# First attention: scores product behind P V, rows of the next tile turned ahead of the query-key product, output work of VectorE behind the statistics

### Which function is being tuned?

```python
h = _modulate(_layernorm(x), shift_msa, scale_msa)
x = x + gate_msa[:, None, :] * _attention(h, padding_mask, qkv_w, qkv_b, proj_w, proj_b)

def _attention(x, padding_mask, qkv_w, qkv_b, proj_w, proj_b):
    ...
    attn = jnp.einsum('bhnd,bhmd->bhnm', q, k) * scale
    mask = padding_mask[:, None, :] & padding_mask[:, :, None]
    attn = jnp.where(mask[:, None, :, :], attn, -1000000000.0)
    attn = jax.nn.softmax(attn, axis=-1)
    out = jnp.einsum('bhnm,bhmd->bhnd', attn, v)
    out = out.transpose(0, 2, 1, 3).reshape(b, n, cdim)
    return out @ proj_w.T + proj_b
```

### What does the change do?

On TensorE the scores product of tile i-2 moves from behind the turning of rows to directly behind P V; the turning of the second half of the probabilities follows it, then the turning of the rows of tile i+3, and the key or query product comes after these instead of before. On VectorE the low part of the turned output and the normalized output move from the head of the step to behind the layer statistics, directly ahead of the masking of the scores. No instruction and no wait is added or taken away.

```diff
--- before.py
+++ after.py
@@ -528,20 +528,6 @@
                 if isinstance(i, int) and i == 5:
                     dve.wait_ge(s["vb_mm"], 1)
                     nc.vector.tensor_tensor(pbB[:, :], b_pj[:, 0:D], g.pb0, ALU.add).then_inc(s["pb"], 1)
-                if has(-6):
-                    dve.wait_ge(s["o_hi"], i - 5)
-                    nc.vector.tensor_tensor(o_lo[:, :, :], b_pj[:, D:2 * D].rearrange("p (c q) -> p c q", c=DC),
-                                            o_hi[:, :, :].bitcast(F32), ALU.subtract).then_inc(s["o_lo"], 1)
-                if has(-5):
-                    dve.wait_ge(s["o"], i - 4)
-                    heads = b_o[:, 0:H * HV].rearrange("p (h d) -> p h d", d=HV)
-                    nc.vector.reciprocal(rs[:, :], heads[:, :, HD0]).then_inc(s["recip"], 1)
-                    dve.wait_ge(s["recip"], i - 4)
-                    if has(-6):
-                        dve.wait_ge(s["oT"], i - 5)
-                    nc.vector.tensor_tensor(o_sb[:, :].rearrange("p (h d) -> p h d", h=H), heads[:, :, 0:HD0],
-                                            rs[:, :].unsqueeze(2).to_broadcast([P, H, HD0]), ALU.mult)\
-                        .then_inc(s["normed"], 1)
                 if has(2):
                     at = slice(turn % 2 * P, (turn % 2 + 1) * P)
                     dve.wait_ge(s["hT"], i + 3)
@@ -581,6 +567,20 @@
                     tables(2 * FIRST, len(jobs))
                     dve.wait_ge(s["gate_mm"], 1)
                     nc.vector.tensor_tensor(gates[:, :], b_o[:, :], gbias, ALU.add).then_inc(s["gate_out"], 1)
+                if has(-6):
+                    dve.wait_ge(s["o_hi"], i - 5)
+                    nc.vector.tensor_tensor(o_lo[:, :, :], b_pj[:, D:2 * D].rearrange("p (c q) -> p c q", c=DC),
+                                            o_hi[:, :, :].bitcast(F32), ALU.subtract).then_inc(s["o_lo"], 1)
+                if has(-5):
+                    dve.wait_ge(s["o"], i - 4)
+                    heads = b_o[:, 0:H * HV].rearrange("p (h d) -> p h d", d=HV)
+                    nc.vector.reciprocal(rs[:, :], heads[:, :, HD0]).then_inc(s["recip"], 1)
+                    dve.wait_ge(s["recip"], i - 4)
+                    if has(-6):
+                        dve.wait_ge(s["oT"], i - 5)
+                    nc.vector.tensor_tensor(o_sb[:, :].rearrange("p (h d) -> p h d", h=H), heads[:, :, 0:HD0],
+                                            rs[:, :].unsqueeze(2).to_broadcast([P, H, HD0]), ALU.mult)\
+                        .then_inc(s["normed"], 1)
                 if has(-2):
                     dve.wait_ge(s["s"], i - 1)
                     scores = b_s[:, :].rearrange("p (h k) -> p h k", h=H)
@@ -733,31 +733,6 @@
                                                     PT[:, (turn - 5) % 2, j, toks],
                                                     g.vm[:, (turn - 5) % VB, b, j, :], start=True, stop=True)
                     last.then_inc(s["o"], 1)
-                if has(-4):
-                    pe.wait_ge(s["pT_out"], 2 * (i - 4) + 1)
-                    turn_probs(1)
-                if has(0) and turn % 2 == 0:
-                    pe.wait_ge(s["h_lo"], i + 2)
-                    if isinstance(i, int) and i == 0:
-                        pe.wait_ge(s["own_lo"], 1)
-                        pe.wait_ge(s["table_out"], FIRST)
-                    if has(-2):
-                        pe.wait_ge(s["k_out"], i)
-                    product(b_k, DC, "k")
-                if has(0) and turn % 2 == 1:
-                    if has(-2):
-                        pe.wait_ge(s["q_out"], i - 1)
-                    product(b_q, 0, "q")
-                if has(3):
-                    pe.wait_ge(s["xhat"], i + 4)
-                    if has(-1):
-                        pe.wait_ge(s["vm"], i)
-                    elif later(i + 3):
-                        pe.wait_ge(s["hT"], i + 3)
-                    for c in range(DC):
-                        last = nc.tensor.transpose(b_vx[:, D + c * P:D + (c + 1) * P],
-                                                   xhat[(turn + 3) % 2][:, c * P:(c + 1) * P], ident)
-                    last.then_inc(s["xT"], 1)
                 if has(-2):
                     pe.wait_ge(s["kbd"], i - 1)
                     pe.wait_ge(s["q_out"], i - 1)
@@ -774,6 +749,31 @@
                                                         qT[feats, (turn - 2) // 2 % 2, c, at:at + S],
                                                         kbd[feats, c, :, toks], start=True, stop=True)
                     last.then_inc(s["s"], 1)
+                if has(-4):
+                    pe.wait_ge(s["pT_out"], 2 * (i - 4) + 1)
+                    turn_probs(1)
+                if has(3):
+                    pe.wait_ge(s["xhat"], i + 4)
+                    if has(-1):
+                        pe.wait_ge(s["vm"], i)
+                    elif later(i + 3):
+                        pe.wait_ge(s["hT"], i + 3)
+                    for c in range(DC):
+                        last = nc.tensor.transpose(b_vx[:, D + c * P:D + (c + 1) * P],
+                                                   xhat[(turn + 3) % 2][:, c * P:(c + 1) * P], ident)
+                    last.then_inc(s["xT"], 1)
+                if has(0) and turn % 2 == 0:
+                    pe.wait_ge(s["h_lo"], i + 2)
+                    if isinstance(i, int) and i == 0:
+                        pe.wait_ge(s["own_lo"], 1)
+                        pe.wait_ge(s["table_out"], FIRST)
+                    if has(-2):
+                        pe.wait_ge(s["k_out"], i)
+                    product(b_k, DC, "k")
+                if has(0) and turn % 2 == 1:
+                    if has(-2):
+                        pe.wait_ge(s["q_out"], i - 1)
+                    product(b_q, 0, "q")
                 if has(-6):
                     pe.wait_ge(s["o_lo"], i - 5)
                     for kc in range(DC):
```

### What did one profiled run look like?

How to read it: one execution, slowest core, us unless ns; L and a number is a source line. 1 busy time by engine, 2 the same in 40 slices (tenths; PEclk the granted TensorE clock), 3 DMA queues, 4 the chain that set the end, 5 groups by cost and what they waited for, 6 DMA issues and landing times. The chain is left out here.

```text
span 2481.6 us, 67114 instructions
## 1 busy us (share of the span) xinstructions
PE 2349.0 (95%) x24912; PEld 2077.4 (84%) x24912; DVE 1906.0 (77%) x3763; ACT 1552.9 (63%) x2982; POOL 1038.9 (42%) x939
## 2 busy tenths in 40 slices
PE   7999999999999899999999999999999727999997
PEld 5888888799999788888888888888888626999996
DVE  6999999776666688888888888888888686666663
ACT  5888888766666465656556565655656454556553
POOL 4888888400000143434434344343434203445543
PEclk8999999999999899999999999999999856999998
DMA  4111110110110100000000000000000122333423
GB/s 142 39 38 42 38 39 27 49 33 21 32 32 21 37 14 16 15 17 13 17 13 17 17 13 17 13 17 13 17 17 13 36 38 70 91 92 84 96 50 34
DMA packets 78720, 89.21 MB, mean 36 GB/s; under 512 B 18480, under 2 KB 72496, under 8 KB 76080
## 3 DMA queue, kind: packets, MB, share of 16 engines
q1 hardware_dynamic: 66352, 71.10, 9.2%
q0 software_dynamic: 12288, 17.05, 4.2%
HBM read 62.42 MB, written 25.69 MB: 36 GB/s over the span
## 5 line engine op out<-in xcount | busy, mean ns | idle before, releaser
L1275 POOL TENSOR_TENSOR a_rq<-a_vq,minus_half 128x8 f32<-128x8 f32 x256 | 417.6, 1641 | 97.9 <-DVE a_vq L1299 97.9
L1222 ACT ACTIVATE a_sq<-a_bqk 128x512 f32<-128x512 f32 x256 | 152.8, 597 | 351.3 <-PE a_bqk L126 351.3
L1270 POOL TENSOR_TENSOR a_rstd<-a_veps,minus_half 128x1 f32<-128x1 f32 x63 | 34.8, 552 | 580.4 <-DVE a_veps L1346 580.4
L124 PE MATMUL a_bqk<-wqk_hi,a_h_lo 128*128 128x512 f32 x512 | 207.6, 405 | 3.5 <-DVE a_h_lo L1315 3.5
L126 PE MATMUL a_bqk<-wqk_hi,a_h_hi 128*128 128x512 f32 x512 | 201.2, 393 | 0.0
L125 PE MATMUL a_bqk<-wqk_lo,a_h_hi 128*128 128x512 f32 x512 | 201.0, 393 | 0.0
L1291 DVE TENSOR_TENSOR a_qk<-a_bqk,a_rq 128x512 f32<-128x512 f32 x256 | 175.9, 687 | 29.8 <-POOL a_rq L1275 29.7
L1899 ACT ACTIVATE e_u<-e_bu,e_b 128x512 f32<-128x512 f32 x128 | 88.3, 690 | 157.1 <-PE e_bu L126 155.2
L2041 DVE TENSOR_TENSOR e_u_lo<-e_u,e_u_hi 128x512 fp32r<-128x512 f32 x128 | 88.9, 695 | 127.1 <-ACT e_u_hi L1904 126.4
L1207 ACT COPY a_vs<-a_ba 64x512 f32<-64x512 f32 x256 | 148.8, 581 | 53.6 <-PE a_ba L126 48.9
L1283 DVE TENSOR_REDUCE a_ss<-a_sq 128x8 f32<-128x512 f32 x256 | 173.7, 679 | 2.7 <-ACT a_sq L1222 1.0
(11 more groups left out here) (329 smaller groups left out, 8057.0 us busy)
## 6 DMA issues: line engine op xcount, KB each, us to landing
a_qk<-gates_of_rows SPq DMA_DIRECT2D x32, 256.0 KB, 4.3
tokens<-a_xs SPq DMA_DIRECT2D x64, 128.0 KB, 1.7
out<-a_xs SPq DMA_DIRECT2D x64, 128.0 KB, 1.7
e_w<-in_fc1s SPq DMA_DIRECT2D x8, 1024.0 KB, 5.0
e_w<-in_fc2s SPq DMA_DIRECT2D x8, 1024.0 KB, 4.8
a_gate<-gates_of_rows SPq DMA_DIRECT2D x122, 64.0 KB, 2.5
X<-in_x SPq DMA_DIRECT2D x56, 128.0 KB, 2.1
wst<-in_qkv_w SPq DMA_DIRECT2D x16, 128.0 KB, 2.5
```

The costliest lines, as they stand in the source:

```text
L124: tensor.matmul(to, w_lo, x_hi, start=start, stop=False)
L1222: nc.scalar.activation(sq[:, n * BK:(n + 1) * BK], b_qk[:, n * BK:(n + 1) * BK], ACT.Square).then_inc(s["sq"], 1)
L1275: nc.gpsimd.tensor_tensor(rq[:, 8 * n:8 * n + 8], vq[:, 8 * n:8 * n + 8], g.mhalf[:, 0:8], ALU.pow).then_inc(s["rq"], 1)
```

### How fast was the old version?

| | |
|---|---|
| median of 3 runs | 2480.53 us |
| the profiled execution | 2483.42 us |
| its span in the trace | 2481.6 us |
| granted TensorE clock, mean over the span | 0.964 |
| busy, share of the span: TensorE matmul | 95% |
| TensorE weight load | 84% |
| VectorE | 77% |
| ScalarE | 63% |
| GpSimd | 42% |

### What was expected?

TensorE was taken to bound the first attention, 64 tiles of 6.60 us; saving 0.05 us of weight-load idle a tile, about 3 us (at most about 11), gave 2477 us, within 2465 to 2486.

### What happened to the run time?

About level: a run takes 0.48% less time than it did.

The changed kernel takes 2468.11 us (median of 5 runs, 2465.28 to 2471.20) against 2480.39 us of the kernel before (5 runs, 2479.71 to 2481.22): a ratio of 0.9952 with a 95% interval of 0.9942 to 0.9963, or 12.3 us less. This ratio and the later ones are estimated from all runs of both kernels, so they can differ in the last digits from the quotient of the medians.

A forecast was written before the change was run, and what follows sets the result against it.

The forecast's parts named there:

- the forecast's sum: First attention: 0.05 us saved a tile, at most 0.17; over 64 tiles about 3 us, at most about 11.
- The bound: Steady part of the first attention: TensorE sets the pace, busy 120.00 of 120 us; VectorE 108.54, ScalarE 106.61.
- The mis-sized term: TensorE's weight-load idle at shape changes: one change falls away, much idle already hidden; 0.05 us a tile saved, at most 0.17.
- TensorE's two waits: Scores' wait for VectorE's subtraction and row turning's for ScalarE's copy (ends 245.03, new place about 245.2) should hold.
- The rival: TensorE behind subtraction and values copy: either 0.15 us late every tile adds 10 us, 2490 us; slower by over 0.2%: 0.19.
- the moved output work: VectorE's chain keeps 6.37 us of work a tile; this work fills the time it would wait for the scores.

### Why was the prediction right, and which term was too small?

**Direction and range.** Forecast were 2477 us within 2465 to 2486, with 0.37 for faster by over 0.2% and more, 0.44, for a time within 0.2%. Measured were 2468.11 us, 0.48% less. So the likeliest outcome did not come. The 12.3 us even pass the 11 us that the forecast's sum allowed at most; the time lies in the range because the range was drawn wider than the sum. The bound was read rightly: TensorE sets the pace of the first attention, its work stays the same, and only idle of the weight loads between groups of products could be saved. In the trace the 63 tiles between the first and the last masking shrank from 414.4 to 402.4 us, and what follows them kept its 2030 us.

**The main cause.** One change of shape a tile, from products over TensorE's full 128 by 128 array to products over a part of it, is gone. Before, the scores (64 by 64) followed full-array transposes, and 0.41 us passed from the load of the first of two transposes to that of the scores; where a full-array product follows the same transposes, as after the change, 0.22 us pass. The difference, 0.19 us, times 63 is 12.0 us of the 12.3 measured; all but 0.02 us of it is printed as idle of the weight loads ahead of the scores. With four full-array transposes put back between P V and the scores that idle of 0.17 us came back, the transposes took 0.59 us for 0.39, and the kernel took 2480.34 us, ratio 0.9995 to before.

The Trainium skill, "TensorEngine Tiling (Array Packing)", section "Tiling Modes", says that a change of tiling mode, not of the tile alone, drains TensorE. The traces agree in that the step from 128 by 128 to smaller tiles costs time: 0.19 to 0.21 us ahead of the scores in three orders of the work, and 0.42 - 0.22 = 0.20 us ahead of P V. For the step from P V's 128 by 64 to the scores' 64 by 64, also a change of mode, they show no idle: P V, whose loads alone fill 1.01 us, takes 1.05 us up to the scores and 1.06 us up to full-array transposes.

**The mis-sized term.** The forecast took the printed idle of the weight loads at shape changes, said that much of it "lies under matmuls still streaming", and put the saving at 0.05 us a tile, 0.17 at most. That step failed for the idle ahead of the scores: all of its 0.17 us was exposed, and the cost is a little more than the profile prints, 0.19 us. TensorE's matmuls were busy for 120.00 of 120 us all the while, so a full busy row did not mean that this idle was hidden. Of the 0.39 us behind the scores, which stayed, no run shows how much is exposed. Three microseconds were forecast where 12 came.

**The waits.** That TensorE's two waits would hold, for VectorE's subtraction ahead of the scores and for ScalarE's copy of the values ahead of the turning of rows, was right. The subtraction ends 0.86 us ahead of the scores' new place. ScalarE's copy of the values ends 0.13 us ahead of the turning of rows, close to the 0.17 us forecast from an end at 245.03 and a place at 245.2. The rival, a wait of 0.15 us in each tile, did not come, but it was the right danger: with the rows turned 0.4 us after P V, TensorE waited 0.90 us a tile for that copy and the kernel took 2528.34 us. With the rows left behind the key or query product it waited 1.00 us a tile for ScalarE's modulation, ahead of the values, and the kernel took 2531.28 us. With VectorE's output work left at the head of the step the subtraction came too late in nearly every second tile, and the scores started 0.15 us later there. The prediction did not say that the second part of the change was needed for the first; it was.

**VectorE's part.** It was forecast that the moved output work would fill the time in which VectorE would wait for the scores. VectorE's waits for scores ahead of the masking did fall, from 18.0 us over the whole kernel to 1.3, but that is not what was needed: with TensorE's order alone they are 0.2 us, with VectorE's alone 8.1, so the earlier scores are enough to take them away. What VectorE's order does on top is to bring the subtraction in time. Without it TensorE stood idle for 0.19 us ahead of the scores in nearly every second tile, and the scores started 0.23 us after the subtraction in each of these. The loop took 4.4 us longer than in the changed kernel; the whole took 2471.08 us, though the intervals of these two kernels overlap. By itself VectorE's order gives nothing (2480.48 us, ratio 1.0003).

**What stays open.** Why VectorE's old order makes the subtraction late in every second tile is not worked out. With transposes between P V and the scores the profiled loop was still 2.5 us shorter than before (411.9 us); the rows place that in the turning of rows, which takes 0.17 us directly behind the scores, but no run shows why. How much of the earlier start in the profiles is the clock's is not isolated either; the loop's 12.0 us do not need it.

### What carries over to other kernels?

Where TensorE never rests, read the idle of its weight loads ahead of each part-array group that follows a full-array one, reckon with all of it as lost, as the 0.17 us were here, and order the groups so that part-array products adjoin. Before a group is moved, write down for every bank it shares with a copy how long that copy takes and what work of TensorE is left to cover it: 0.13 us of margin sufficed for this change, and in two variants, where the turning of rows came too soon after P V or too shortly before the values product, a wait of 0.90 or 1.00 us a tile made the kernel 2% slower. When a stage is shortened on the busiest engine, look next at the engine that had the smallest wait; here VectorE's 0.23 us a tile was used up, and only then did its order matter.

### What did the runs show of the hardware that was not expected?

The change of shape costs the same behind two short transposes (0.41 for 0.22 us), behind four (0.59 for 0.39) and behind twelve long products (0.33 for 0.12 us between loads), so the length of the group ahead did not hide it.

VectorE's normalizing of rows (L557 before, L543 after) became slower without a change to it: in the window of 120 to 360 us it took 405 ns on average before and 525 ns after, while VectorE's other instructions kept their durations to 3%. Here are its lines of that window and those of GpSimd's low part, before and then after (count | busy us, mean ns | idle before):

```profile
L557 DVE TENSOR_SCALAR a_xhat<-X,a_mv,a_rstd 128x256 f32 x37 | 15.0, 405 | 0.0
...
L467 POOL TENSOR_TENSOR pair_lo<-a_hT,pair_hi 128x256 fp32r<-128x256 f32 x37 | 30.7, 829 | 11.5 <-DVE pair_hi L550 11.5
```

```profile
L543 DVE TENSOR_SCALAR a_xhat<-X,a_mv,a_rstd 128x256 f32 x37 | 19.4, 525 | 0.0
...
L467 POOL TENSOR_TENSOR pair_lo<-a_hT,pair_hi 128x256 fp32r<-128x256 f32 x37 | 26.9, 728 | 0.0
```

In the tile shown after, it runs from 245.89 to 246.49 beside GpSimd's product with the gate (245.61 to 246.34), which had begun first: so it is in every tile of that window, with 0.30 to 0.47 us of the product left, and the normalizing takes 452 to 616 ns. Before, the normalizing began first and took 402 to 408 ns, and GpSimd's low part, begun beside it, was the one that took longer: 829 ns on average, for 728 after. With VectorE's old order on TensorE's new one it is 404 and 835 ns again. So in these three kernels the one that began second took longer. Not every overlap does it: with the rows turned behind the key or query product, a GpSimd product with 0.15 to 0.24 us left did not slow the normalizing (405 ns). The Trainium skill, "GPSIMD Engine Reference", section "1. Specifications", says that GpSimd shares its SBUF interfaces with VectorE and contends with some of its instructions; the rows fit that, but no run here took GpSimd's work away to show it. The 0.12 us a tile that the normalizing takes more come out of VectorE's slack, which is nearly gone: TensorE's tile of 6.40 us now stands beside a VectorE that waits for no scores.
